# A two-layer window-attention and Fourier-mixer kernel: the second norm in two halves, the next job's first scores moved into its gap

### What is the reference?

```
h = layernorm(x); windows of 14x14 (padded)
q, k, v = h @ qkv_w + qkv_b          # 12 heads of 16
attn = q k^T / 4 + rel_h + rel_w     # 196 x 196 for each head
out = softmax(attn) v @ proj_w + proj_b
x = x + out
y = layernorm(x)                     # the "second norm"
x = x + gelu(y @ w1 + b1) @ w2 + b2  # 192 -> 768 -> 192
```

### Which lines change?

**On TensorE** the four projection products go to banks 4, 5, 2, 3 in place of 0, 1, 4, 2. So banks 0 and 1 are free earlier, and early scores 0 and 1 stand ahead of `transpose_y`; score 2 stands between the second and the third pair of up tiles, score 3 behind the third, and scores 4 to 11 go two to a tile of down products, behind f = 1 and f = 4. Values 1 moves behind `transpose_y`. `transpose_y` goes tile by tile, two tiles for each half of the norm.

**On VectorE** the statistics are closed and the variance is handed over for tiles 0 and 1, then for tiles 2 and 3 (`moments_2`); `normalise` comes in two halves. `k_low(n + 1, 1)` moves ahead of `divide(n, 2)`. `r_low(n + 1, 1, 1)` moves from ahead of the norm to behind it. Row maxima 0 to 3 are placed by the new scores: two ahead of `norm_stats(n + 2)`, two behind it, and then two to a down tile where there were three.

**On GpSimd** `rsqrt` of the second norm is two instructions of 2 columns in place of one of 4. ScalarE's and SP's order is the same.

```diff
-PROJ_BANK = (0, 1, 4, 2)
+PROJ_BANK = (4, 5, 2, 3)
...
@@ scores
                     need(pe, "max", n - 1, HEADS - 1 + i)
-                    need(pe, "x1", n - 1, 4)
@@ project_out
-                    need(pe, "max", n, HEADS)
...
             def transpose_y(n):
-                need(pe, "xn2", n, 1)
-                for g in range(G):
-                    for t in range(TILES):
+                for t in range(TILES):
+                    if t % 2 == 0:
+                        need(pe, "xn2", n, t // 2 + 1)
+                    for g in range(G):
                         last = t_.transpose(...)
-                    last.then_inc(S["x2_mm"], 1)
+                        if t + 1 == TILES:
+                            last.then_inc(S["x2_mm"], 1)
...
@@ TensorE, the tail of a job
                     transpose_bias(n + 1, 1, 1)
                     values_in(n + 1, 0)
-                    values_in(n + 1, 1)
+                    early_scores(n + 1, 0)
+                    early_scores(n + 1, 1)
...
                 transpose_y(n)
                 if more:
+                    values_in(n + 1, 1)
                     values_in(n + 1, 2)
...
                 for p in range(MC // 2):
                     up(n, p)
+                    if more and p:
+                        early_scores(n + 1, p + 1)
...
-                if more:
-                    early_scores(n + 1, 0)
-                    early_scores(n + 1, 1)
                 for t in range(TILES):
                     for f in range(MC):
                         down(n, t, f)
-                        i = 3 * t + f // 2 + 2
-                        if more and f % 2 and i < EARLY:
-                            early_scores(n + 1, i)
+                        if more and f in (1, 4):
+                            early_scores(n + 1, 4 + 2 * t + f // 4)
...
@@ GpSimd
+            def rsqrt_2(n, part):
+                need(pool, "veps2", n, part + 1)
+                need(pool, "xn2", n - 1, 2)
+                t = slice(2 * part, 2 * part + 2)
+                g_.tensor_tensor(rstd[:, 1, t], veps[:, 1, t], half_pow[:, t], ALU.pow).then_inc(S["rstd2"], 1)
...
@@ VectorE
+            def moments_2(n, part):
+                need(dve, "stats2", n, part + 1)
+                for t in (2 * part, 2 * part + 1):
+                    last = v.bn_aggr(moments[:, 1, t, :], stats[:, 1, t, :])
+                last.then_inc(S["aggr2"], 1)
+                need(dve, "aggr2", n, part + 1)
+                need(dve, "rstd2", n - 1, 2)
+                t = slice(2 * part, 2 * part + 2)
+                v.tensor_scalar(veps[:, 1, t], moments[:, 1, t, 1], EPS[layer(n)], None, ALU.add).then_inc(S["veps2"], 1)
...
             def add_projection(n):
                 for step in range(TILES + 1):
...
-                last.then_inc(S["stats2"], 1)
-                need(dve, "stats2", n, 1)
-                moments_of(n, 2)
+                    if step in (2, TILES):
+                        last.then_inc(S["stats2"], 1)
+                    if step >= 3:
+                        moments_2(n, step - 3)
...
+            def normalise(n, part):
+                need(dve, "rstd2", n, part + 1)
+                if part == 0:
+                    need(dve, "x2_mm", n - 1, 2)
+                for t in (2 * part, 2 * part + 1):
+                    last = normalise_tile(n, 2, t)
+                last.then_inc(S["xn2"], 1)
...
@@ VectorE, the tail of a job
+                if more:
+                    k_low(n + 1, 1)
                 divide(n, 2)
...
                 if more:
-                    k_low(n + 1, 1)
...
                 add_projection(n)
-                if more:
-                    r_low(n + 1, 1, 1)
...
-                normalise(n, 2)
+                normalise(n, 0)
+                normalise(n, 1)
+                if more:
+                    r_low(n + 1, 1, 1)
                 place_y(n)
...
+                if more:
+                    for i in range(2):
+                        early_max(n + 1, i)
                 if n + 2 < JOBS:
                     norm_stats(n + 2)
+                if more:
+                    for i in range(2, 4):
+                        early_max(n + 1, i)
...
-                        for i in range(3 * t, 3 * t + 3):
+                        for i in range(2 * t + 4, 2 * t + 6):
                             early_max(n + 1, i)
                     add_mlp(n, t)
```

More of the change, by code:

```diff
@@ L784, in _, with rsqrt_1 @@
             pool.wait_ge(preset, PRESETS)
[L786 to L789, removed]
+            def rsqrt_1(n):
+                need(pool, "veps1", n, 1)
+                need(pool, "xn1", n - 1, 1)
+                g_.tensor_tensor(rstd[:, 0, :], veps[:, 0, :], half_pow[:, :], ALU.pow).then_inc(S["rstd1"], 1)
+            def rsqrt_2(n, part):
[3 more added lines that the diff above has]
+                g_.tensor_tensor(rstd[:, 1, t], veps[:, 1, t], half_pow[:, t], ALU.pow).then_inc(S["rstd2"], 1)
             def sum_q(n, g):
@@ L805, in add_down_bias @@
             def add_down_bias(n):
-                need(pool, "xn2", n, 1)
+                need(pool, "xn2", n, 2)
                 pool.wait_ge(ld_back[layer(n)], LD_BACK)
@@ L839, in unfold_output @@
                     last.then_inc(S["unfolded"], 1)
-            rsqrt(0, 1)
+            rsqrt_1(0)
             sum_q(0, 0)
-            rsqrt(1, 1)
+            rsqrt_1(1)
             normalise(1)
@@ L855, in _ @@
                     fold_input(0)
-                rsqrt(n, 2)
+                rsqrt_2(n, 0)
+                rsqrt_2(n, 1)
                 add_down_bias(n)
                 if n + 2 < JOBS:
-                    rsqrt(n + 2, 1)
+                    rsqrt_1(n + 2)
                     normalise(n + 2)
@@ L874, in _ @@
             dve.wait_ge(preset, PRESETS)
[L876 to L881, removed]
-                v.tensor_scalar(veps[:, k - 1, :], moments[:, k - 1, :, 1], EPS[layer(n)], None, ALU.add)\
-                    .then_inc(S[f"veps{k}"], 1)
             def norm_stats(n):
@@ L894, in norm_stats @@
                 need(dve, "xn1", n - 1, 1)
-                moments_of(n, 1)
+                for t in range(TILES):
+                    last = v.bn_aggr(moments[:, 0, t, :], stats[:, 0, t, :])
+                last.then_inc(S["aggr1"], 1)
+                need(dve, "aggr1", n, 1)
+                need(dve, "rstd1", n - 1, 1)
+                v.tensor_scalar(veps[:, 0, :], moments[:, 0, :, 1], EPS[layer(n)], None, ALU.add).then_inc(S["veps1"], 1)
+            def moments_2(n, part):
[7 more added lines that the diff above has]
+                v.tensor_scalar(veps[:, 1, t], moments[:, 1, t, 1], EPS[layer(n)], None, ALU.add).then_inc(S["veps2"], 1)
             def add_projection(n):
@@ L903, in add_projection, with normalise_tile, normalise_first @@
                         last = v.bn_stats(stats[:, 1, step - 1, :], x(n)[:, step - 1, :])
-                last.then_inc(S["stats2"], 1)
-                need(dve, "stats2", n, 1)
-                moments_of(n, 2)
-            def normalise(n, k):
-                need(dve, f"rstd{k}", n, 1)
-                need(dve, ["xT_mm", "x2_mm"][k - 1], n - 1, 2)
-                for t in range(TILES):
-                    last = v.tensor_scalar(xn[:, k - 1, t, :], x(n)[:, t, :], moments[:, k - 1, t, 0:1],
-                                           rstd[:, k - 1, t:t + 1], ALU.subtract, ALU.mult)
-                last.then_inc(S[f"xn{k}"], 1)
+                    if step in (2, TILES):
+                        last.then_inc(S["stats2"], 1)
+                    if step >= 3:
+                        moments_2(n, step - 3)
+            def normalise_tile(n, k, t):
+                return v.tensor_scalar(xn[:, k - 1, t, :], x(n)[:, t, :], moments[:, k - 1, t, 0:1],
+                                       rstd[:, k - 1, t:t + 1], ALU.subtract, ALU.mult)
+            def normalise_first():
+                need(dve, "rstd1", 0, 1)
+                for t in range(TILES):
+                    last = normalise_tile(0, 1, t)
+                last.then_inc(S["xn1"], 1)
+            def normalise(n, part):
[5 more added lines that the diff above has]
+                last.then_inc(S["xn2"], 1)
             def place_x(n):
@@ L1046, in _ @@
             norm_stats(0)
-            normalise(0, 1)
+            normalise_first()
             place_x(0)
```

2 lines of the change are left out of this document (1 added, 1 removed).

### What did one profiled run look like?

One profiled execution on the slowest core, in us unless ns is written; L12 is line 12 of the kernel. 1 busy time (PEld: TensorE's weight loads), 2 busy tenths in 40 slices (PEclk: granted clock), 3 DMA queues, 4 the chain that ended last, 5 costly groups with the idle time before them and its releaser, 6 DMA issues.

```text
span 686.7 us, 14745 instructions
## 1 busy us (share of the span) xinstructions
PE 618.6 (90%) x5696; PEld 472.8 (69%) x5696; DVE 358.1 (52%) x981; ACT 334.7 (49%) x807; POOL 127.0 (18%) x164
## 2 busy tenths in 40 slices
PE   3879998999899989989999999998999898799996
PEld 2567757876777667775777577757875786576674
DVE  4466345735473547362655365536543674516665
ACT  3346643664266426643474337453655266415453
POOL 1700050004000310023001400150004000412220
PEclk9999999999999999999999999999999999999999
DMA  4692840076006800570047002800181000000000
GB/s 109 152 211 72 198 108 1 3 175 176 1 3 146 192 0 3 123 174 6 3 87 165 15 3 63 184 22 3 38 190 40 2 3 1 1 23 1 24 24 23
DMA packets 33174, 47.51 MB, mean 69 GB/s; under 512 B 5562, under 2 KB 14330, under 8 KB 33106
## 3 DMA queue, kind: packets, MB, share of 16 engines
q1 hardware_dynamic: 31874, 46.18, 28.8%
q10 hardware_dynamic: 1232, 0.40, 0.2%
HBM read 7.25 MB, written 1.57 MB: 13 GB/s over the span
## 4 chain that ended last, share of the span: by engine, by line
issue 57%; PE 22%; POOL 11%; DVE 4%; DMA 3%; ACT 2%; SPq 0%; POOLq 0%; ACTq 0%; DVEq 0%
PE bank L390 3%; POOL xn L815 3%; POOL q_nat L796 2%; PE bank L498 2%; PE bank L580 2%; PE bank L631 2%; POOL rstd L789 2%; PE bank L517 2%; PE bank L625 1%; DMA q_aug<-negT 1%; POOL x_all L808 1%; POOL x_all L802 1%; PE bank L468 1%; PE bank L571 1%; PE bank L614 1%
## 5 line engine op out<-in xcount | busy, mean ns | idle before, releaser
L1236 ACT ACTIVATE PT<-bank 98x392 f32<-98x392 f32 (+1 forms) x288 | 136.8, 490 | 150.7 <-PE bank L498 146.6
L959 DVE TENSOR_REDUCE neg_max<-bank 98x2 f32<-98x392 f32 x192 | 104.9, 561 | 103.8 <-PE bank L468 103.4
L498 PE MATMUL bank<-q_aug,k_aug 127*98 127x196 f32 (+1 forms) x672 | 113.1, 264 | 1.4 <-DMA q_aug<-negT 0.5
L468 PE MATMUL bank<-k_aug,q_aug 126*98 126x196 f32 x384 | 86.2, 310 | 11.2 <-DVE neg_max L959 9.9
L498 PEld LDWEIGHTS bank<-q_aug,k_aug 127*98 127x98 f32 (+1 forms) x672 | 88.1, 168 | 11.4 <-ACT PT L1236 5.8
L796 POOL TENSOR_TENSOR q_nat<-st_q 96x392 f32<-96x392 f32 (+2 forms) x48 | 24.9, 546 | 335.0 <-DVE st_q L927 335.0
L580 PE MATMUL bank<-w_down,PT 128*128 128x192 f32 x384 | 76.8, 331 | 5.6 <-ACT PT L1267 5.6
L390 PE MATMUL bank<-xT,w_qkv 97*96 97x256 f32 (+2 forms) x272 | 76.3, 397 | 1.8 <-ACT xT L1173 1.4
L468 PEld LDWEIGHTS bank<-k_aug,q_aug 126*98 126x98 f32 x384 | 55.3, 165 | 28.2 <-DVE neg_max L959 16.1
L580 PEld LDWEIGHTS bank<-w_down,PT 128*128 128x128 f32 x384 | 61.9, 191 | 7.2 <-ACT PT L1267 6.9
L517 PE MATMUL bank<-PT,v_aug 98*32 98x196 f32 (+1 forms) x1344 | 61.8, 308 | 0.0
(11 more groups left out here) (94 smaller groups left out, 949.6 us busy)
## 6 DMA issues: line engine op xcount, KB each, us to landing
q_aug<-st_q SPq DMA_DIRECT2D x64, 192.0 KB
k_aug<-st_k SPq DMA_DIRECT2D x64, 192.0 KB, 4.7
q_aug<-st_r SPq DMA_DIRECT2D x64, 168.0 KB
x_all<-in_x SPq DMA_DIRECT2D x4, 384.0 KB, 6.4
q_aug<-negT ACTq DMA_DIRECT2D x96, 1.5 KB
k_aug<-st_p SPq DMA_DIRECT2D x16, 74.2 KB, 2.5
w_up<-in_w_up SPq DMA_DIRECT2D x2, 576.0 KB, 4.9
w_down<-in_down_w SPq DMA_DIRECT2D x4, 288.0 KB, 5.5
```

Source lines behind the costliest of these rows:

```text
L468: last = t_.matmul(b[0:HALF, WIN * r:WIN * r + WIN], q_aug[0:NEG, h, c + HALF * r:c + HALF * r + HALF], k_aug[0:NEG, h, c:c + WIN], start= ...
L498: last = t_.matmul(b[0:keys, m * k:m * k + m], k_aug[0:NEG + 1, h, c + keys * k:c + keys * k + keys], q_aug[0:NEG + 1, h, c:c + m], start= ...
L959: ins = v.tensor_reduce(neg_max[0:HALF, slot(n, u), e:e + 5:4], b[0:HALF, 0:2 * WIN] .rearrange("p (r m) -> p r m", r=2), AX.X, ALU.max, n ...
L1236: s.activation(PT[0:rows, i % 8, 0:m], bank[2 + i % 2][0:rows, 0:m], ACT.Exp).then_inc(S["exp"], 1)
```

### How long did it take before?

| | |
|---|---|
| median of 3 runs | 690.07 us (688.18 to 692.04) |
| the profiled execution | 688.57 us, span in the trace 686.7 us |
| TensorE busy, matmul / weight loads | 618.6 us (90%) / 472.8 us (69%) |
| VectorE, ScalarE, GpSimd busy | 358.1, 334.7, 127.0 us |
| granted TensorE clock | 1.0 of full in all 40 slices |

### What happened to the run time?

Change in run time: -1.7%.

The changed kernel takes **678.19 us** (median of 5 runs, 677.07 to 682.86), the kernel before 690.07 us: ratio 0.9834, 95% interval 0.9803 to 0.9864. Forecast were 677.9 us and a range of 673.5 to 684.5.

What follows compares the result with a forecast made beforehand. TensorE was taken to bound the kernel, so only its waits or work pay; -1.69 us a tail times seven (-11.8) and -0.4 for the last job give -12.2 us: 677.9 us from 690.07, range 673.5 to 684.5.

Steps and rivals of the forecast that it cites:

- Low part of the keys: Second lot of bias products: made ahead of the division, k_low lets it start 0.45 us sooner; the division stays just hidden.
- The power of two columns: GpSimd in the second norm: each half's power takes about 0.67 us, against 1.03 for 4 columns.
- The likeliest of the rivals: GpSimd's power of 2 columns costs 1.03 us like that of 4; 0.68 us a tail more, 682.7 us; chance 0.28.
- The 0.1 us for the two engines at SBUF: Norm's gap: allowance of 0.1 us for VectorE and GpSimd working at SBUF together, from longest power row less median.
- rival 2: GpSimd's second power waits for VectorE's first half at SBUF; 0.49 us a tail later, 681.3 us; chance 0.12.
- What the change pays: Norm's gap: bias piece (0.81 us) and values 1 now follow the norm, so up tiles start 0.88 us later.
- Scores 0 and 1 in the gap: TensorE in the norm's gap: the two scores, 0.43 us together, fill idle time and cost nothing.
- rival 4: Early score 0 waits for the next job's transfers and delays the norm's transposes; 690.5 us or slower; chance 0.04.
- Score 2: Among the up tiles on TensorE: adds half of 0.43, 0.22 us.
- Down tiles: First down product to score 12: four waits for row maxima, 1.91 us, go and two scores leave; 2.34 us shorter.
- The sum: Whole tail: -0.45 + 0.88 + 0.22 - 2.34 = -1.69 us, times seven -11.8; with the last job -12.2 us.
- The last job: Last job, without a next job's front: second transposes are 4 in place of 8, another -0.4 us.

Runs made afterwards that it cites:

- k_only: Kernel before with only the low part of the next job's keys made ahead of the division on VectorE: median 688.19 us, ratio 0.9979 (0.9950 to 1.0009).
- bias_back: Changed kernel with the last bias piece again ahead of the norm's application and values 1 ahead of its transposes: 673.20 us, ratio to before 0.9754.
- copy_behind: Changed kernel with ScalarE's copy of values 1 behind its place_y instead of ahead: 678.81 us, ratio to before 0.9841.
- whole_norm: Changed kernel with the second norm in one piece again (one hand-over, one power of 4 columns): 683.03 us, ratio to before 0.9897.
- scores_out_of_gap: Changed kernel with scores 0 and 1 behind the first pair of up tiles instead of in the norm's gap: 680.21 us, ratio to before 0.9870.
- max_ahead: Kernel before with only VectorE's order in the down tiles changed, row maxima four, three, three, two instead of three each: 680.88 us, ratio 0.9873.
- values_last: bias_back with values 2 behind the last up tile, their copy behind the gelus, scores 2 and 3 behind the norm's transposes, maxima 0 and 1 ahead of place_y: 669.76 us.
- scores_only: Kernel before with only the scores' part: new projection banks, scores 0 to 3 early, two scores and two maxima to a down tile: 674.18 us, ratio 0.9779.

### Why was the prediction right, point by point?

- **Low part of the keys**, forecast 0.45 us and a wait of 0.3. Measured: wait 0.34 for 0.77, so 0.43. k_only shows it alone.
- **The power of two columns**, forecast 0.67 us between the bounds 0.52 and 1.03. Measured 0.716 (median of 16), 0.05 more. Two and four columns give 0.16 us a column and 0.40 fixed, where I had taken 0.32 as fixed. The likeliest of the rivals, all of it fixed, falls. The 2.6 cycles an element that the Trainium skill gives for a plain two-input operation (GPSIMD Engine Reference, section 3.1) are no measure of the power: by them two columns fewer would have saved nearly nothing, and they saved 0.31 us.
- **The 0.1 us for the two engines at SBUF** had no ground in the end: the 16 powers lie within 0.700 to 0.726. It made up for two small misses, the second power's 0.05 us and another 0.05 since the norm's second half takes 0.67 us and not the half of 1.24. So the norm's end came out at 162.18 on the prediction's clock, exactly the forecast, by luck: small errors of opposite sign. The meeting that rival 2 feared did not cost anything: by rows 162.37 and 163.12 above the second power (from 163.11) runs beside VectorE's first half (from 163.12), and that half takes 0.67 us, as the second does with no power beside it. The exclusive lock on the shared ports that the Trainium skill describes (SBUF — State Buffer, section "SBUF: two separate sides") holds there for VectorE's two-port modes and for instructions with two inputs in SBUF. No run here shows in which mode the norm ran, so these rows are no test of it.
- **What the change pays.** Forecast: up tiles 0.88 us later though the norm is 0.68 sooner. Measured 0.82 (9.76 for 8.94 from the projection) with the norm 0.68 sooner. bias_back shows that the moved bias piece and values 1 are the price, copy_behind that 0.33 of it is ScalarE's order, whole_norm that without the halves it would be 0.7 more.
- **Scores 0 and 1 in the gap**: free, as forecast; scores_out_of_gap shows the 0.4 us they cost elsewhere. Their transfers were there in time (no wait ahead of the row at 162.71), so rival 4 did not happen. **Score 2**: from up to down 0.13 more, forecast 0.22.
- **Down tiles**: forecast 9.27 us with no waits, measured 9.37. The cause that was named, a maximum behind an addition, is shown by max_ahead. The working named it for maximum 3 alone; it holds for 6 and 9 too.
- **The sum**: forecast -1.69 us a tail; from projection to projection it is 69.01 for 70.71 on the timelines of job 1, so -1.70. The two distances around the change of layer, from job 2's and from job 3's projection, shrank by 2.05 each, which the working left out as "a little more". From job 0's projection to job 7's the change takes 12.2 us; with the keys' 0.4 ahead of it and the last job's 0.4 the traces give 13.0 us, 0.8 more than forecast. The medians differ by 11.9. That the forecast of 677.9 came within 0.3 of 678.19 is in part luck, for the median of before that it starts from is 690.07, and the three later sets of runs of before have 688.85 to 688.91.
- **The last job**, forecast -0.4: in this profile it cannot be read, for the clock fell there; in values_last, which has the same last tail and a full clock there, from the projection to the up tiles are 8.55 us for 8.94, so -0.39. The norm ends only 0.08 sooner there (6.71 us behind the projection for 6.79), so the gain is the four transposes that no longer follow it, as forecast.
- **The range.** Its lower end is worked out a little wide: the power at 0.52 and no meeting at SBUF are 0.15 and 0.1 us a tail, so 1.75 us and not 1.6, and with the scatter of 2 that is 674.1 and not 673.5. Nothing hangs on it.

The part that my working did not ask about is whether the change was a good bargain. Its gain is the down tiles' (2.24) and the keys' (0.43). The halves and the bias piece's new place, taken together, lose: 0.8 us a tail against doing neither.

### What carries over to other kernels?

Filler work under a wait is free only where it stands; when it is moved behind the wait, its length joins the chain. Here a piece of 0.81 us left the shadow of a power of 1.03 and dragged a product, a copy and an activation along, more than the split norm gave. And when a busy engine waits for a quick one, read the quick engine's order first: three row maxima, each with one addition ahead of it, cost as much a tail as this whole change brought. Where runs scatter by 4 us for another reason, the distance between two equal places of a periodic trace tells parts of 0.3 us apart (here equal distances repeat to 0.05 us).

### What did the runs show of the hardware that I had not expected?

TensorE's granted clock is not the same from run to run of one kernel. In the profiles it falls at three places of the program only: between about 30 and 60 us, behind the last job's projection, and in the last 20 us. Stretches of the changed kernel's profile (the column behind POOL is the clock):

```profile
0.00:30.00 30.00, 16.05 (x120) 11.30 (x120) 14.05 (x40) 11.85 (x20) 12.95 (x23) 1.00 0.57 132
30.00:34.00 4.00, 2.21 (x68) 1.94 (x68) 0.58 (x3) 0.90 (x2) 3.60 (x3) 0.81 0.81 172
34.00:46.00 12.00, 10.52 (x41) 8.91 (x40) 6.23 (x17) 1.91 (x7) 0.00 (x0) 0.50 0.79 165
...
50.00:54.00 4.00, 3.06 (x28) 2.70 (x26) 2.97 (x8) 2.83 (x8) 0.00 (x0) 1.00 0.76 177
579.00:583.00 4.00, 3.11 (x22) 2.81 (x20) 2.42 (x10) 2.50 (x4) 0.00 (x0) 1.00 0.00 0
583.00:589.00 6.00, 3.60 (x25) 3.23 (x25) 4.12 (x14) 1.93 (x3) 4.33 (x5) 0.71 0.00 0
586.00:591.00 5.00, 3.98 (x13) 2.58 (x12) 1.74 (x3) 1.35 (x2) 4.90 (x7) 0.50 0.01 3
```

At the start, where TensorE was busy about half of the first 30 us, the clock is at 0.50 (1.2 GHz) for 12 us and more; in the profile of before it stayed at full, with nearly the same work in that place. The first projection moved from 85.3 to 89.4 us. The second fall is in the last job, behind a stretch in which TensorE stands still for 2.56 us after the projection. That alone does not bring it: values_last has the same 2.56 us with the clock at 1.00 around it, and the kernel before has 2.34 there, also at 1.00. The third fall is at the very end: of the last 5 us of this profile TensorE is busy for 0.27. The mean clock of a run sorts the times: whole_norm took 680.02 and 680.37 us at 0.995, and 685.69 and 686.22 at 0.985 and 0.982. Over all the runs with a clock on record, 4 of 27 of the kernel before were at 0.990 or below, and 22 of 47 of the changed kernel and its variants. So the falls came more often in the kernels with an edited order, and took back part of what it gains; but they are not tied to one part, since k_only had 5 of 10 and scores_only 0 of 4. What brings them is open.
